# Graph layers on one core: ring slots given in order of release, a last chunk in one piece, x W0 two blocks ahead

## What was changed

A chunk beyond the first six takes the slot of the chunk released six releases ahead in the order of release, and its load waits for that count of releases; the number of slots stays. x W0 is computed two blocks ahead, behind the product instead of in front of it, SyncE issues the loads of x one block sooner, and 18 warm-up matmuls replace 6. In the fourth stage the products by rows, the output sums, the scales and the last step come one chunk later, the stores two. The last chunk is a normal product of 512 columns in the row's own accumulator, turned by ScalarE in two halves; VectorE makes the last output tile, stored by itself.

```diff
--- before.py
+++ after.py
@@
 P = 128
 TPB = 4
 BLK = P * TPB
-HALF = BLK // 2
 RING = 6
 EPS = 1e-5
-WARM = 6
+WARM = 18
 def graph_kernel(nc, xT_b, x_t, adj_b, adjT_b, coef_t, W0, bias, W_in, W_out, ident_d, out):
@@
             ranked(m)
     for n in y_rest + list(range(N2, N4)):
         ranked(n)
+
+
+    order = sorted(rank, key=rank.get)
+    slot_of, landed, landings = [], [], [0] * RING
+    for n in range(N4):
+        slot = n if n < RING else slot_of[order[n - RING]]
+        landings[slot] += 16 if n else 0
+        slot_of.append(slot)
+        landed.append(landings[slot])
     NAT_Z, NAT_O, NAT_H, NAT_Y = NB, 2 * NB, 3 * NB, 4 * NB
@@
         s_tz = sem("turned_by_act")
         s_ys = sem("y_part_saved")
         s_std = sem("deviation_ready")
-        s_lp = sem("last_part_saved")
+        s_lh = sem("last_half_turned")
         s_out = sem("out_ready")
         s_xlo = sem("x_lo_ready")
@@
         s_x1 = sem("x1_ready")
         s_var = sem("variance_ready")
         s_rs = sem("scale_shift_ready")
+        s_fin = sem("last_tile_ready")
         s_dve = sem("dve_step")
         s_rel = sem("chunks_released")
         s_z1 = sem("z_done")
         s_o = sem("o_done")
         s_n = sem("nat_filled")
-        s_h = sem("last_half_done")
         small = [(ident[:], ident_d), (coef[:], coef_t),
                  (bias_b[:], bias.rearrange("(a f) -> a f", a=1).broadcast_to([P, P])),
@@
         def block_of(I):
             return slice(TPB * I, TPB * I + TPB)
-
-        def loads(n):
-            return 16 * (n // RING + (1 if n % RING else 0))
-
         @block.sync
         def _(sp):
             def load(n):
                 if n >= RING:
-                    sp.wait_ge(s_rel, rank[n - RING])
+                    sp.wait_ge(s_rel, n - RING + 1)
                 a, b = chunks[n]
                 src = adj_b if N2 <= n < N3 else adjT_b
-                sp.dma_start(raw[n % RING][:], src[a, b]).then_inc(s_raw[n % RING], 16)
+                sp.dma_start(raw[slot_of[n]][:], src[a, b]).then_inc(s_raw[slot_of[n]], 16)
+
+            def load_xT(n):
+                b = chunks[n][0]
+                sp.dma_start(rows[:, block_of(b)].rearrange("p t f -> p (t f)"), xT_b[b]).then_inc(s_xT[b], 16)
             def store(r, tiles):
                 I = ROWS4[r]
@@
                 sp.dma_start(out[P * lo_t:P * hi_t, :].rearrange("(t p) f -> p t f", p=P),
                              rows[:, lo_t:hi_t, :]).then_inc(s_st, 16)
+            load_xT(0)
             J, I = chunks[0]
             for t in range(TPB):
                 sp.dma_start(raw[0][:, t], adjT_b[J, I, :, t]).then_inc(s_piece[t], 16)
+            load_xT(1)
             for n in range(1, N4):
-                if n < NB:
-                    b = chunks[n][0]
-                    sp.dma_start(rows[:, block_of(b)].rearrange("p t f -> p (t f)"), xT_b[b]).then_inc(s_xT[b], 16)
+                if n + 1 < NB:
+                    load_xT(n + 1)
                 load(n)
                 if n == NB - 1:
                     for dst, s in small:
@@
                     b = n - 2 * NB
                     sp.wait_ge(s_xlo, NB)
                     sp.dma_start(rows[:, block_of(b)], x_t[:, block_of(b)]).then_inc(s_x, 16)
-                if n - 14 in last4:
-                    r = last4.index(n - 14)
+                if n - 16 in last4:
+                    r = last4.index(n - 16)
                     sp.wait_ge(s_out, r + 1)
                     store(r, range(TPB))
             for r in range(NB - 1):
-                if last4[r] + 14 >= N4:
+                if last4[r] + 16 >= N4:
                     sp.wait_ge(s_out, r + 1)
                     store(r, range(TPB))
-            for h in range(2):
-                sp.wait_ge(s_out, NB + h)
-                store(NB - 1, range(2 * h, 2 * h + 2))
-            sp.wait_ge(s_st, 16 * (NB + 1))
+            sp.wait_ge(s_out, NB)
+            store(NB - 1, range(0, 2))
+            sp.wait_ge(s_out, NB + 1)
+            store(NB - 1, range(2, 3))
+            sp.wait_ge(s_fin, 1)
+            store(NB - 1, range(3, 4))
+            sp.wait_ge(s_st, 16 * (NB + 2))
         @block.scalar
         def _(act):
             def split(n):
-                slot = n % RING
+                slot = slot_of[n]
                 K, C = chunks[n]
                 if n:
-                    act.wait_ge(s_raw[slot], loads(n))
+                    act.wait_ge(s_raw[slot], landed[n])
                 if n < N1 or N2 <= n < N3:
                     for t in range(TPB):
                         if n == 0:
@@
                                                 bias=shift[:, k % 2, t:t + 1], scale=rstd[:, k % 2, t:t + 1])
                 last.then_inc(s_out, 1)
-
             act.dma_start(w0[:], W0).then_inc(s_w0, 16)
-            b = chunks[0][0]
-            act.dma_start(rows[:, block_of(b)].rearrange("p t f -> p (t f)"), xT_b[b]).then_inc(s_xT[b], 16)
             def row_end(n, behind):
                 return (n - behind - (NB - 1)) // NB if (n - behind) % NB == NB - 1 else -1
@@
                 if n >= N2 and 0 <= J < NB:
                     turn_h(J)
                 for r in range(NB - 1):
+                    if n == last4[r] + 8:
+                        put_out(NB + r, r, range(TPB))
                     if n == last4[r] + 7:
-                        put_out(NB + r, r, range(TPB))
-                    if n == last4[r] + 6:
                         deviation(NB + r, slice(0, TPB))
-            act.wait_ge(s_rel, rank[N4 - 2])
-            act.wait_ge(s_ty, NB - 1)
-            nc.scalar.activation(part[:, NB - 2], acc4[(NB - 1) % 4], ACT.Copy).then_inc(s_lp, 1)
-            for h in range(2):
-                deviation(2 * NB - 1 + h, slice(2 * h, 2 * h + 2))
-                put_out(2 * NB - 1 + h, NB - 1, range(2 * h, 2 * h + 2))
+
+            act.wait_ge(s_rel, rank[N4 - 1])
+            act.wait_ge(s_n, NAT_Y + NB - 2)
+            for at in (slice(0, 2 * P), slice(2 * P, 4 * P)):
+                nc.scalar.activation(turned[:, 1, at], acc4[3][:, at], ACT.Copy).then_inc(s_lh, 1)
+            deviation(2 * NB - 1, slice(0, 2))
+            put_out(2 * NB - 1, NB - 1, range(0, 2))
+            deviation(2 * NB, slice(2, 4))
+            put_out(2 * NB, NB - 1, range(2, 3))
         @block.vector
         def _(dve):
@@
                 dve.wait_ge(s_dve, steps[0])
             def low(n):
-                slot = n % RING
+                slot = slot_of[n]
                 if n == 0:
                     for t in range(TPB):
                         dve.wait_ge(s_hi0, t + 1)
@@
                 if n == N3 + 1:
                     inverse(1)
                 for r in range(NB - 1):
+                    if n == last4[r] + 7:
+                        out_scale(NB + r, slice(0, TPB))
                     if n == last4[r] + 6:
-                        out_scale(NB + r, slice(0, TPB))
-                    if n == last4[r] + 5:
                         out_block(NB + r, r, range(TPB), NAT_Y + r)
                     if n == last4[r] + 3:
                         y_sum(r)
             r = NB - 1
-            for h in range(2):
-                at = slice(HALF * h, HALF * h + HALF)
-                dve.wait_ge(s_lp, 1)
-                dve.wait_ge(s_h, h + 1)
-                dve.wait_ge(s_n, NAT_Y + r - 1)
-                nc.vector.tensor_tensor(turned[:, r % 2, at], accB[:, h, at], part[:, NB - 2, at],
-                                        ALU.add).then_inc(s_ty, 1)
-                if h == 1:
-                    out_block(NB + r, r, range(2), NAT_Y + r)
-                    out_scale(NB + r, slice(0, 2))
-            out_block(NB + r + 1, r, range(2, TPB), NAT_Y + r + 1)
-            out_scale(NB + r + 1, slice(2, TPB))
+            out_block(NB + r, r, range(0, 2), NAT_Y + r)
+            out_scale(NB + r, slice(0, 2))
+            out_block(NB + r + 1, r, range(2, 4), NAT_Y + r + 1)
+            out_scale(NB + r + 1, slice(2, 4))
+            dve.wait_ge(s_rs, NB + 1)
+            row = TPB * NB - 1
+            k = (NB + r + 1) % 2
+            nc.vector.tensor_scalar(rows[:, row], rows[:, row], mv[:, k, 3, 0:1], rstd[:, k, 3:4],
+                                    ALU.subtract, ALU.mult).then_inc(s_fin, 1)
         @block.tensor
         def _(pe):
             def product(acc, r_hi, r_lo, K, n, first, last):
-                h, l = hi[n % RING], lo[n % RING]
+                h, l = hi[slot_of[n]], lo[slot_of[n]]
                 if n:
                     pe.wait_ge(s_hi, n)
                 for t in range(TPB):
                     if n == 0:
                         pe.wait_ge(s_hi0, t + 1)
                     nc.tensor.matmul(acc, r_hi[:, TPB * K + t], h[:, t], start=(first and t == 0), stop=False)
+                    if n < NB and t == 0:
+                        pe.wait_ge(s_xlo, n + 1)
                     nc.tensor.matmul(acc, r_lo[:, TPB * K + t], h[:, t], start=False, stop=False)
```

(39 more changed lines are left out.)

## What the kernel has to compute

```python
def layernorm(x, eps=1e-05):
    m = mean(x, axis=-1, keepdims=True); v = var(x, axis=-1, keepdims=True)
    return (x - m) / sqrt(v + eps)

def L0(x):                                   # U = Vt = adj
    xw = x @ weight
    scale = sum(d_list * filt * d_list, axis=0)
    return adj @ (scale[:, None] * (adj @ xw)) + bias

def message(X, A, W):
    deg = sum(A, axis=1, keepdims=True)
    return (A / where(deg > 0, deg, 1.0)) @ X @ W

x = layernorm(x + L0(x))
out = layernorm(x + message(x, adj, W_in) + message(x, adj.T, W_out))
```

## Where the time went without the edit

| | before |
|---|---|
| median of 3 runs | 801.25 us (800.77 to 801.82) |
| profiled execution | 801.91 us, span 799.9 us |
| mean granted TensorE clock | 0.976 |
| TensorE busy | 756.0 us (95%) |
| VectorE busy | 551.9 us (69%) |
| ScalarE busy | 475.9 us (60%) |
| HBM read, written | 205.95 MB, 2.10 MB |

### One profiled run, no edit

How to read it: one execution, slowest core, us unless ns; L and a number is a source line. 1 busy time by engine, 2 the same in 40 slices (tenths; PEclk the granted TensorE clock), 3 DMA queues, 4 the chain that set the end, 5 groups by cost and what they waited for, 6 DMA issues and landing times.

```text
span 799.9 us, 9057 instructions
## 1 busy us (share of the span) xinstructions
PE 756.0 (95%) x3346; PEld 614.4 (77%) x3346; DVE 551.9 (69%) x650; ACT 475.9 (60%) x1171; POOL 0.2 (0%) x4
## 2 busy tenths in 40 slices
PE   7998799999999897999999999999999999999994
PEld 5776687878778686878888888888888888877773
DVE  3775465747273543678666465988888889889994
ACT  5857474737171635414343245998988987576753
POOL 0000000000000000000000000000000000000000
PEclk8998999999999999999999999999999999999998
DMA  8929484645371906536545557999999999999860
GB/s 343 409 104 408 156 336 193 228 187 233 125 296 32 377 12 263 211 105 211 192 177 209 167 204 280 384 365 368 364 365 365 382 366 367 344 371 343 324 240 27
DMA packets 35531, 208.63 MB, mean 261 GB/s; under 512 B 3616, under 2 KB 8480, under 8 KB 11040
## 3 DMA queue, kind: packets, MB, share of 16 engines
q1 hardware_dynamic: 35200, 207.73, 68.1%
q10 hardware_dynamic: 288, 0.33, 0.1%
HBM read 205.95 MB, written 2.10 MB: 260 GB/s over the span
## 4 chain that ended last, share of the span: by engine, by line
PE 75%; DVE 11%; ACT 6%; DMA 6%; issue 2%; SPq 0%; ACTq 0%; DVEq 0%
PE accB L542 14%; PE accB L549 14%; PE accB L543 14%; PE accA L549 11%; PE accA L542 10%; PE accA L543 10%; DVE lo L343 6%; DMA raw<-in_adjT_b 5%; ACT hi L242 3%; ACT hi L247 2%; DVE rows L460 1%; ACT rows L283 1%; DVE stats L403 1%; PE nat L564 1%; PE nat L581 1%
## 5 line engine op out<-in xcount | busy, mean ns | idle before, releaser
L343 DVE TENSOR_TENSOR lo<-raw,hi 128x2048 fp32r<-128x2048 f32 x191 | 433.6, 2288 | 195.6 <-ACT hi L242 156.4
L242 ACT ACTIVATE hi<-raw 128x512 fp32r<-128x512 f32 x512 | 315.4, 620 | 128.3 <-DMA raw<-in_adjT_b 108.5
L542 PE MATMUL accA<-hi,x_hi 128*128 128x512 f32 x440 | 179.8, 409 | 22.6 <-ACT hi L242 22.6
L543 PE MATMUL accA<-hi,x_lo 128*128 128x512 f32 x440 | 176.8, 402 | 0.0
L247 ACT ACTIVATE hi<-raw 128x2048 fp32r<-128x2048 f32 x64 | 121.0, 1908 | 61.3 <-DMA raw<-in_adjT_b 61.3
L549 PE MATMUL accA<-lo,x_hi 128*128 128x512 f32 x440 | 122.7, 402 | 0.6 <-DVE lo L343 0.6
L542 PEld LDWEIGHTS accA<-hi,x_hi 128*128 128x128 f32 x440 | 85.3, 194 | 43.8 <-ACT hi L242 25.3
L542 PE MATMUL accB<-hi,v_hi 128*128 128x512 f32 x256 | 101.4, 396 | 0.8 <-DVE turned L399 0.8
L549 PEld LDWEIGHTS accA<-lo,x_hi 128*128 128x128 f32 x440 | 84.2, 193 | 22.7 <-DVE lo L343 4.2
L542 PE MATMUL accB<-hi,x_hi 128*128 128x512 f32 x256 | 100.9, 394 | 0.0
L543 PE MATMUL accB<-hi,v_lo 128*128 128x512 f32 x256 | 100.3, 392 | 0.0
(11 more groups left out here) (72 smaller groups left out, 366.1 us busy)
## 6 DMA issues: line engine op xcount, KB each, us to landing
raw<-in_adjT_b SPq DMA_DIRECT2D x127, 1024.0 KB, 5.9
raw<-in_adj_b SPq DMA_DIRECT2D x64, 1024.0 KB, 4.9
rows<-in_x_t SPq DMA_DIRECT2D x8, 256.0 KB, 10.1
rows<-in_xT_b SPq DMA_DIRECT2D x7, 256.0 KB, 11.9
out<-rows SPq DMA_DIRECT2D x7, 256.0 KB, 5.7
raw<-in_adjT_b SPq DMA_DIRECT2D x4, 256.0 KB, 5.7
rows<-in_xT_b ACTq DMA_DIRECT2D x1, 256.0 KB, 5.7
out<-rows SPq DMA_DIRECT2D x2, 128.0 KB, 1.8
```

Of the source, the lines that this page charges most:

```text
L242: last = nc.scalar.activation(hi[slot][:, t], raw[slot][:, t], ACT.Copy, accum_out=sums[:, TPB * K + t, C:C + 1])
L343: nc.vector.tensor_tensor(lo[slot][:], raw[slot][:], hi[slot][:], ALU.subtract).then_inc(s_lo, 1)
L542: nc.tensor.matmul(acc, r_hi[:, TPB * K + t], h[:, t], start=(first and t == 0), stop=False)
L543: nc.tensor.matmul(acc, r_lo[:, TPB * K + t], h[:, t], start=False, stop=False)
```

## Timing with the edit

Faster: a run takes 4.7% less time than it did.

The changed kernel takes 763.18 us (762.53 to 763.68, 4 runs) against 801.01 us (800.66 to 801.82) for the kernel before: ratio 0.9526, 95% interval 0.9509 to 0.9542. The profiled execution has a span of 761.9 us against 799.9 us, 38.0 us less, and a mean granted clock of 0.997 against 0.976.

The account below looks back on a forecast made before the run. TensorE was taken to bound the kernel, with one product of twelve matmuls every 2.75 us. The sum 801.25 - 21 - 8 - 3 - 4 - 1 = 764.25 us gave a forecast of 764.5 us, range 759 to 773 us.

Parts of the forecast that it names:

- About 21 us of idle time in the first stage goes away: First stage: of TensorE's 22.6 us in eight waits for ScalarE's split, 21 us go, loads starting up to four chunks sooner.
- the case for about 803 us: Whole kernel: loads still late for early rows' single products, VectorE's moved work delays the end; about 803 us, slower 0.02.
- 8 us of lost clock comes back: First stage: the clock falls with a wait, 0.83 from 60 to 80 us; an estimated 8 us for all eight waits.
- Fourth stage: 3 us: Fourth stage: the 4.1 us of waits for the turned sum mostly go; with VectorE over 90% busy, 3 us won.
- End: 4 us: Last chunk: 2.53 us wait and 5.1 us half-rate product against 2.75 us; of 4.9 us, some 1 us returns, 4 won.
- the half rate of the last product: End: the last chunk's product was taken to run in halves at half rate, 5.1 us against 2.75 us.
- Start: 1 us won: Start: second block's x W0 leaves the first product's path, warm-up raises the clock sooner, ScalarE's splits still pace; 1 us.

## Looking back

### Why the prediction was right, and where its terms were off

Forecast were 764.5 us (759 to 773) and a faster kernel; the time is 763.18 us, ratio 0.9526. The main cause is the order in which slots are given. With slots modulo six, a diagonal chunk, kept for a second use four chunks later, held up every load behind it though the slots of three later chunks had already come free. That change alone took the kernel from 800.13 to 766.69 us and the waits for the high part from 22.6 to 0.5 us; everything else of the change without it gave 796.62 us, with 25.5 us of such waits.

- *About 21 us of idle time in the first stage goes away, as loads in order of release start sooner.* Right: the waits for the high part fell from 22.6 to 3.2 us in all, and 2.8 us of the rest belong to the start. SyncE issued the next four chunk loads from 45.65 us on instead of 56.20. So the loads did not still come too late for the single products, as the case for about 803 us had it.
- *8 us of lost clock comes back.* A little high: with the waits kept but filled by idle matmuls, the kernel took 794.29 us instead of 800.13, the mean granted clock of the trace was 0.996 instead of 0.976, and the stage became 5.9 us shorter, or 7.0 us if only the stretches behind the waits are counted. The level is seen in the rows: behind a wait of 4.6 us a matmul takes 0.80 us and the stretch is granted 0.83; with the wait filled, 0.50 us and 1.00, so part of the stretch had been at 1.2 GHz instead of 2.4 GHz. The Trainium skill says the same in TensorE: Matmul & The Clock Gate, "What's actually happening": throttled is the default, and activity releases it. By that rule filling the waits alone should bring the clock back, and the trace agrees (1.00 in the stretch from 60 to 80 us).
- *Missing from the sum: what a wait costs beyond its row.* The first stage gave 34.0 us where 21 + 8 = 29 us were put down. Behind two waits of 1.99 and 2.28 us the clock stayed up, and still the stretches from one turning of results to the next were 2.78 and 3.04 us longer than with the order of release alone: 0.8 us a wait beyond its row. Seven waits of 22.3 us by their rows, 0.8 us more for each and 7.0 us of clock make 34.9 us, near the 34.5 us by which the order of release alone shortened the stage. A chunk that comes late also has its low part late: the product behind a wait took 3.38 us to the next one instead of 2.75 us. And the wait is counted from a matmul's modelled end. The Trainium skill, Perfetto Trace Analysis, "Tensor Engine Instruction (MATMUL, LD_WEIGHTS)", calls that end an estimate rather than an observation of the array; here a row of 0.39 us stands against starts 0.23 us apart.
- *Fourth stage: 3 us.* Mis-sized: 1.4 us. The 4.1 us of waits for the turned sum did go, but the output steps, a chunk later in VectorE's queue, now delay two low parts, with waits of 1.1 and 1.4 us. With only these steps put back, those waits shrank to 0.4 us, the 4.1 us returned, and the kernel took 764.75 us.
- *End: 4 us.* High: 3.1 us by the traces of two kernels that differ there in the last chunk. The wait of 2.5 us ahead of it is gone and its product takes 3.51 us instead of 4.82 us; 0.6 us comes back after it (9.6 us from product to end against 9.0). The forecast took the half rate of the last product as given, but it is not steady: behind a wait of 2.5 us each time, that product took 5.05 us in the kernel before, 4.82 us with the order of release alone and 3.43 us, at full rate, with the waits of the first stage filled. Against the last of these the new end gives only 1.7 us.
- *Start: 1 us won.* Wrong in sign: 0.7 us was lost in the traces. x W0 of the second block, put behind the first product, leaves ScalarE idle for 1.72 us, and ScalarE's split paces the second product. With x W0 of that block ahead again, the second product started at 15.13 us instead of 16.80 us. The loss is rather 1.8 us than 0.7: two other kernels with the old start reached the second product at 15.01 and 15.07 us, where the clock of the first 20 us was 1.00 and not 0.83 as in the trace of the kernel before. The longer warm-up holds the first x W0 up as well: with 6 matmuls it started at 4.08 us, not 7.77 us.

That the forecast came within 1.3 us is partly luck, as errors offset each other: 5 us too little in the first stage, 2.3 us too much behind it, 1.7 us too much at the start.

### What to carry to other kernels

When buffers of a ring are not released in the order in which they were filled, give each new load the buffer released longest ago, not n modulo the ring's length; the symptom is transfers that pause, then a burst, and an engine idle behind it, once per late release. Count a stall as more than its row: add the clock behind it, where it falls, and, where the late data passes through several engines, the restart (here 0.8 us a stall beyond its row). Before a step is moved later in one engine's order, look who waits for its result at that place: here TensorE's order moved a wait onto ScalarE, and VectorE's later output steps turned one wait into another.

### What was not expected of the hardware

- The clock's rise at the start differs from run to run of the same head: with 6 warm-up matmuls and the old order, the first 20 us were granted 0.83 in the trace of the kernel before but 1.00 with the order of release alone, where the second product started at 16.12 and 15.01 us. The 18 warm-up matmuls took 6.75 us in the changed kernel and 5.57 us in the one with slots modulo six. So a difference of 1 us at the start is within what two traces with the same head can show; the distance from the first x W0 to the second product (9.03, 9.04 and 9.05 us in three traces of the new order) is steadier.
- Waits of about 2 us were not all alike: from the end of those at 136.68 and 176.99 us to the next turn, the kernel before took 1.4 and 1.1 us more than with the waits filled, but behind those at 219.88 and 264.59 us no more (22.60 against 22.59 us, 25.34 against 25.34 us). The shorter two (1.87 and 1.97 us) were the ones that cost clock, the longer two (1.99 and 2.28 us) were not. At the end of the kernel a wait of 2.5 us was followed by half rate in two traces and by full rate in a third.
